# Reordering the experts of a GNN + mixture-of-experts kernel by their row counts, and moving the shared experts' pieces and the base addition with them

## The chip, the cores and the metric

The kernel runs on one core of one Trainium2 chip. The metric is the device time of one execution in microseconds (us). The kernel before was run three times: 761.85 us is the median (758.52 to 764.03). A profiled execution of its own is what all rows below come from.

The core has a matrix engine (TensorE, called PE in the profile), a vector engine (VectorE, DVE), an activation engine (ScalarE, ACT), a general engine (GpSimd, POOL) and a fifth one that only issues transfers and waits (SyncE, SP). Transfers run on 16 DMA engines. Each of these five executes its own instructions strictly in the order in which they are written; they meet through semaphores.

## The reference, cut to what matters

```python
x = x + gnn(layernorm(x), edges)          # 625 rows of 512; two products with batch norms
h = layernorm(x)                          # 625 x 512
shared = sum(swiglu(h, sWg[e], sWu[e], sWd[e]) for e in range(2))
probs = softmax(h @ Wr)                   # 64 experts
top_w, top_i = top_k(probs, 6)            # weights renormalised to 1
routed = sum(swiglu(h, Wg[e], Wu[e], Wd[e]) * gate[:, e:e+1] for e in range(64))
out = x + (shared + routed + h)
# swiglu(x, wg, wu, wd) = (silu(x @ wg) * (x @ wu)) @ wd, all three 512 x 512, float32
```

Each row goes to 6 of 64 experts, so an expert has some 59 rows on the mean. An expert's three matrices are 1024 KB each, 192 MB for all, and each has to be fetched once.

## The kernel before

The first 160 us or so hold the graph part, the layer norm and the routing. This document is about what follows: a loop over 64 **positions** j, one expert each.

**Which expert stands where.** Positions 0 to 5 hold experts 0 to 5 as they are (`FIXED = 6`), so that work can start before the counts are sorted. The others are sorted by their number of rows, greatest first. `RANK` (L62) says which rank stands at a position: in the kernel before positions 6 to 46 hold ranks 22 to 62, positions 47 to 62 ranks 6 to 21 (the fullest ones), position 63 rank 63. `CAPS` (L64) is 96 slots for ranks below 22 and 64 slots for the others; I call them **heavy** and **light**. `ROWS` (L63) is the number of rows that are really gathered: 96, 80, 64, 60, 56 or 52 by rank. On TensorE a heavy expert needs, beside the 64-slot tiles (L1460), a second set for the 32 slots above 64 (L1467).

**TensorE's iteration j** (from L1530): gate and up products of j; transposition of h of j-1 (L1497); transposition of the gathered rows of j+1 (L1453), which waits for gather j+1; the slot product of j+3, from which the row numbers come; the piece of a shared expert, if one stands at j; the down product of j-1. I call the time from one transposition of h to the next a step.

**Shared experts.** Their work is cut into 26 pieces: per expert 8 gate/up pieces (L1423, L1433) and 5 down pieces (L1444). Three are placed by hand; the other 23 are spread evenly over the positions in `free` (L335): 6 to 46 without 12 and 13. The last one comes at position 45. Two of SyncE's and ScalarE's tasks hang on them: the second shared expert's weights are fetched when the first one's pieces are done.

**Weights.** SyncE fetches the matrices in the order of use into a ring of 13 slots of 1 MB. A transfer is issued when the product that used the slot before has ended. From position 44 on gate and up matrices come in two parts.

**GpSimd's queue.** For each position it issues an indirect gather of the expert's rows (`gather`, L452; three buffers) and an indirect scatter that adds the result to `out` (`scatter`, L464; three buffers of y). A scatter waits for y, and for the landing of the scatter before it. For j below 50 the gather of position j+5 stands ahead of scatter j; from 50 on that of j+4. Behind scatter 58 (`BASE_AFTER`, L65) the rest of the gathers known by then is issued, one more than usual, and then `add_base` adds x_sb, which holds x, h and the shared experts' sum, to `out` in two transfers (L476). It waits for all shared pieces and for all scatters up to then, and the next scatter waits for its landing. ScalarE copies y of position j into its buffer (L675, L676, for heavy experts four copies more at L679) only when scatter j-3 has landed, and its other work of the loop is queued behind that copy.

Of the kernel before, what the change touches and what calls it, by code (L numbers as in the profile page):

```python
# [21 lines left out]
def gnn_moe_kernel(nc, x_in, src_in, dst_in, eps_in, W1, b1, g1, be1, W2, b2, g2, be2,  # L22
# [4 lines left out]
    E = Wg.shape[0]  # L27
# [30 lines left out]
    FIXED = 6  # L58
    NBIG = 22
    ROW_STEPS = [(0, CAP), (12, 80), (NBIG, BIG), (32, 60), (44, 56), (54, 52)]  # L60
    LAST = 1
    RANK = (list(range(FIXED)) + list(range(NBIG, E - LAST)) + list(range(FIXED, NBIG)) + list(range(E - LAST, E)))  # L62
    ROWS = [[r for a, r in ROW_STEPS if a <= rank][-1] for rank in RANK]  # L63
    CAPS = [CAP if rank < NBIG else BIG for rank in RANK]  # L64
    BASE_AFTER = 58  # L65
    NY = 3
    NEAR = 50
    NREP = 10
# [5 lines left out]
    with ctx:  # L74
# [256 lines left out]
        SPREAD = 8  # L331
        units = [(e, n) for e in range(NS) for n in range(NPIECE)]
        unit_at = {0: units[GAP]}
        late = units[GAP + 1:]
        free = [j for j in range(FIXED, FIXED + E - LAST - NBIG) if j not in (SPREAD + 4, SPREAD + 5)]  # L335
        unit_at.update({free[i * len(free) // len(late)]: u for i, u in enumerate(late)})
        AFTER = min(j for j in unit_at if j > SPREAD + 5)
        assert max(unit_at) < BASE_AFTER

# [4 lines left out]
        def _(sp):  # L344
# [13 lines left out]
            for i, (r, j) in enumerate(items):  # L358
# [17 lines left out]
                if j not in number:  # L376
                    if j == FIXED:
                        sp.wait_ge(s_sorted, 1)
                    number[j] = sp.value_load(order[0:1, RANK[j]:RANK[j] + 1], min_val=0, max_val=E - 1)
                if r == 2 and CAPS[j] == BIG:  # L380
# [23 lines left out]
        def _(pool):  # L404
# [51 lines left out]
            def scatter(j):  # L456

                pool.wait_ge(s_y, j + 1)
                if j >= 1:
                    pool.wait_ge(s_scat, 16 * j)  # L460
                if j == BASE_AFTER + 1:
                    pool.wait_ge(s_base, 32)
                pool.sem_inc(s_go, 1)
                g.indirect_dma_start(out=out,  # L464
                                     out_offset=bass.IndirectOffsetOnAxis(ap=idx_sb[0:ROWS[j], j:j + 1].bitcast(u32), axis=0),
                                     in_=ysb[j % NY][0:ROWS[j], :], in_offset=None, compute_op=ALU.add).then_inc(s_scat, 16)
# [4 lines left out]
            def add_base():  # L471

                pool.wait_ge(s_sy, NS * T)
                pool.wait_ge(s_scat, 16 * (BASE_AFTER + 1))
                for a, b in PARTS:
# [4 lines left out]
            for j in range(E):  # L480
# [3 lines left out]
                scatter(j)  # L484
                if j == BASE_AFTER:
                    for i in range(n, min(E, n + 1)):
# [222 lines left out]
        def _(dve):  # L709
# [256 lines left out]
            def load_order(e):  # L966
                if e == FIXED:
                    dve.wait_ge(s_sorted, 1)
                number = dve.value_load(order[0:1, RANK[e]:RANK[e] + 1], min_val=0, max_val=E - 1)
                at.append(bass.ds(number, 1))  # L970
# [646 lines left out]
```

## Time and profile before

| | us |
|---|---|
| median of 3 runs | 761.85 (758.52 to 764.03) |
| profiled execution, its time | 761.54 |
| its span, first to last instruction | 759.8 |
| outside the span | 1.7 |
| TensorE matmuls busy | 702.9 (93%) |
| TensorE weight loads busy | 475.0 (63%) |
| VectorE busy | 254.2 (33%) |
| ScalarE busy | 215.7 (28%) |
| GpSimd busy | 175.9 (23%) |
| moved by DMA | 236.33 MB, 311 GB/s on the mean of the span |

How to read it: spans are microseconds from the first instruction. A busy share is a mean over stages of different kinds; what a stage is worth has to be read in that stage. In the page's 40 slices (19 us each) TensorE is at nine tenths or more from the 12th to the 38th, and so are the DMA engines. A scatter or gather on GpSimd is busy for 1 to 1.5 us when it is issued, and lands some microseconds later; only the landing releases who waits for it.

### The profile page before, as it was taken

How to read it: one execution, taken by the hardware profiler on the slowest of the kernel's cores; microseconds unless marked ns; L12 is line 12 of the kernel's file. 1: busy time of each engine (PE TensorE's matmuls, PEld its weight loads, DVE VectorE, ACT ScalarE, POOL GpSimd, SP SyncE). 2: the span in 40 equal slices, each digit the busy share in tenths (PEclk: the TensorE clock that was granted, in tenths of full speed). 3: DMA queues.
4: the chain of work that ended last, by engine and by line, in shares of the span. 5: the costliest groups of instructions: out<-in, count | busy, mean ns of one | idle time of the engine just before them, and what ended most of it. 6: DMA issues, size and time to landing. Idle time of an engine off the chain costs nothing. (4 is left out here: it accounts for less than half of the span.)

```text
span 759.8 us, 17361 instructions
## 1 busy us (share of the span) xinstructions
PE 702.9 (93%) x6966; PEld 475.0 (63%) x6966; DVE 254.2 (33%) x794; ACT 215.7 (28%) x526; POOL 175.9 (23%) x157
## 2 busy tenths in 40 slices
PE   2689999889999999999999999999999999999971
PEld 2467776657766666555566666655567767777741
DVE  6965625975121442222121211212222222221000
ACT  5733412412332222212222222222122323333320
POOL 4000000021222222233222332233333333232212
PEclk9999999999999999999999999999999999999986
DMA  8925113336999999999999999999999999999962
GB/s 265 408 85 222 39 72 109 125 91 234 365 369 333 389 380 389 387 392 390 380 374 392 377 393 375 383 393 385 379 379 375 372 371 375 370 371 364 348 210 30
DMA packets 63024, 236.33 MB, mean 311 GB/s; under 512 B 6811, under 2 KB 6975, under 8 KB 51166
## 3 DMA queue, kind: packets, MB, share of 16 engines
q1 hardware_dynamic: 51764, 211.33, 72.8%
q0 software_dynamic: 10144, 20.56, 11.6%
q10 hardware_dynamic: 1034, 3.30, 1.2%
q8 instruction: 58, 0.95, 0.5%
q14 instruction: 24, 0.20, 0.1%
HBM read 222.32 MB, written 12.83 MB: 310 GB/s over the span
## 5 line engine op out<-in xcount | busy, mean ns | idle before, releaser
L464 POOL DMA_INDIRECT out<-ysb,idx_sb x64 | 97.0, 1516 | 276.0 <-issue 184.7
L1460 PE MATMUL ps<-ring,xT 128*64 128x256 f32 x1296 | 148.2, 380 | 0.5 <-DMA ring<-in_L_ffn_Wu 0.5
L452 POOL DMA_INDIRECT xg<-x_tab,idx_sb x64 | 68.0, 1063 | 296.4 <-DVE idx_sb L1017 179.0
L1460 PEld LDWEIGHTS ps<-ring,xT 128*64 128x64 f32 x1296 | 93.4, 137 | 47.7 <-issue 2.1
L1010 DVE TENSOR_REDUCE gates<-ps 128x1 f32<-128x3 f32 (+1 forms) x62 | 10.0, 161 | 333.9 <-PE ps L1368 333.2
L675 ACT ACTIVATE ysb<-ps 64x256 f32<-64x256 f32 x64 | 24.1, 377 | 204.3 <-PE ps L1460 197.4
L1460 PE MATMUL ps<-ring,hTj 128*64 128x256 f32 x624 | 77.7, 392 | 0.5 <-issue 0.5
L1460 PE MATMUL ps<-w,xT 128*64 128x256 f32 x608 | 69.7, 379 | 0.0
L978 DVE TENSOR_TENSOR onehot<-iotaAB,slotv 125x640 bf16<-125x640 f32 (+1 forms) x64 | 67.3, 1051 | 1.4 <-PE ps L1376 0.9
L1460 PEld LDWEIGHTS ps<-ring,hTj 128*64 128x64 f32 x624 | 42.0, 139 | 30.2 <-issue 13.6
L1460 PEld LDWEIGHTS ps<-w,xT 128*64 128x64 f32 x608 | 44.1, 137 | 21.5 <-issue 0.2
L665 ACT ACTIVATE hs<-ps 128x256 f32<-128x256 f32 (+1 forms) x64 | 26.9, 421 | 101.8 <-PE ps L1467 61.3
L669 ACT ACTIVATE hTj<-ps 128x256 f32<-128x256 f32 (+1 forms) x64 | 26.9, 420 | 88.5 <-PE ps L1497 88.5
L1460 PE MATMUL ps<-w,hTj 128*64 128x256 f32 x320 | 40.5, 397 | 2.1 <-ACT hTj L669 2.1
L1074 DVE SCALAR_TENSOR_TENSOR hs<-hs,gates,ps 128x256 f32<-128x256 f32 x64 | 30.5, 476 | 30.7 <-PE ps L1467 16.4
L1423 PE MATMUL ps<-xnT,sw 128*128 128x312 f32 (+1 forms) x128 | 37.6, 436 | 0.4 <-ACT lg L618 0.4
L1444 PE MATMUL ps<-sw,hsT 128*125 128x512 f32 x80 | 36.8, 603 | 0.0
L1433 PE MATMUL ps<-xnT,sw 128*128 128x312 f32 (+1 forms) x128 | 36.5, 427 | 0.0
L1270 PE MATMUL ps<-hT,w 128*128 128x313 f32 x128 | 34.1, 427 | 0.9 <-DVE hT L866 0.9
L1283 PE MATMUL ps<-r,w 128*128 128x313 f32 x128 | 34.1, 426 | 0.0
L1460 PEld LDWEIGHTS ps<-w,hTj 128*64 128x64 f32 x320 | 22.3, 140 | 15.7 <-issue 6.7
L1270 PEld LDWEIGHTS ps<-hT,w 128*128 128x128 f32 x128 | 24.2, 190 | 10.5 <-DVE hT L866 1.1
(245 smaller groups left out, 826.9 us busy)
## 6 DMA issues: line engine op xcount, KB each, us to landing
ring<-in_L_ffn_Wd SPq DMA_DIRECT2D x39, 1024.0 KB, 18.9
ring<-in_L_ffn_Wg SPq DMA_DIRECT2D x27, 1024.0 KB, 18.5
ring<-in_L_ffn_Wu SPq DMA_DIRECT2D x27, 1024.0 KB, 20.4
w<-in_L_ffn_Wd SPq DMA_DIRECT2D x20, 1024.0 KB, 20.3
w<-in_L_ffn_Wg SPq DMA_DIRECT2D x14, 1024.0 KB, 18.6
ring<-in_L_ffn_Wg SPq DMA_DIRECT2D x28, 512.0 KB, 16.8
w<-in_L_ffn_Wu SPq DMA_DIRECT2D x13, 1024.0 KB, 20.3
ring<-in_L_ffn_Wu SPq DMA_DIRECT2D x26, 512.0 KB, 15.7
```

The source lines that it names most:

```text
L452: g.indirect_dma_start(out=xg[j % NX][0:ROWS[j], :], out_offset=None, in_=x_tab, in_offset=bass.IndirectOffsetOnAxis(ap=idx_sb[0:ROWS[j], ...
L464: g.indirect_dma_start(out=out, out_offset=bass.IndirectOffsetOnAxis(ap=idx_sb[0:ROWS[j], j:j + 1].bitcast(u32), axis=0), in_=ysb[j % NY][ ...
L665: sc.activation(o, i, ACT.Silu).then_inc(s_silu, 1)
L669: sc.activation(hTj[:, 0:wide], ps[:, 2, 0:wide], ACT.Copy).then_inc(s_hc, 1)
L978: v.tensor_tensor(onehot[e % 2][:].rearrange("p t a c -> p t (a c)")[:, :, 0:n], iotaAB[0:P, :, :].rearrange("p a c -> p (a c)")[:, 0:n].u ...
L1074: last = v.scalar_tensor_tensor(o, o, ga, u, ALU.mult, ALU.mult)
L1270: last = t_.matmul(ps[:, q + h, 0:HALF], w1[buf][:, k, col:col + 128], halves(hT, k)[h], start=(k == 0), stop=(k == KD - 1))
L1283: last = t_.matmul(ps[:, q + h, 0:HALF], w2[k // KD][:, k % KD, col:col + 128], halves(r1, k)[h], start=(k == 0), stop=(k == KH - 1))
L1423: last = t_.matmul(ps[:, 5, 0:PART[h]], sw[0][:, k, f * 128:(f + 1) * 128], xnT[:, k, c0:c0 + PART[h]], start=(k == 0), stop=(k == KD - 1))
L1433: last = t_.matmul(ps[:, 6, 0:PART[h]], sw[1][:, k, f * 128:(f + 1) * 128], xnT[:, k, c0:c0 + PART[h]], start=(k == 0), stop=(k == KD - 1))
L1444: last = t_.matmul(ps[0:P, 5, :], hsT[:, k, t * P:(t + 1) * P], sw[2][:, k, :], start=(k == 0), stop=(k == KD - 1))
L1460: last = t_.matmul(ps[h * BIG:(h + 1) * BIG, bank, 0:AW], big(k), w[:, k, h * AW:(h + 1) * AW], start=(k == 0), stop=(k == KD - 1))
```

## The change

The experts now stand strictly in the order of their ranks. Positions 6 to 21, the 16 fullest of the sorted ones, are heavy; 22 to 63 are light. The 23 spread pieces of the shared experts go evenly over positions 22 to 56 (`NBIG` to `BASE_AFTER` - 1): they land at 22, 23, 25, 26, 28, 29 and so on, two positions of three, the last one at 55. The base is added behind scatter 57 instead of 58. The number of heavy and light experts, of pieces, gathers, scatters and weight transfers is the same, and so is every size.

```diff
     NBIG = 22
     ROW_STEPS = [(0, CAP), (12, 80), (NBIG, BIG), (32, 60), (44, 56), (54, 52)]
-    LAST = 1
-    RANK = (list(range(FIXED)) + list(range(NBIG, E - LAST)) + list(range(FIXED, NBIG)) + list(range(E - LAST, E)))
+    RANK = list(range(E))
     ROWS = [[r for a, r in ROW_STEPS if a <= rank][-1] for rank in RANK]
     CAPS = [CAP if rank < NBIG else BIG for rank in RANK]
-    BASE_AFTER = 58
+    BASE_AFTER = 57
...
-        free = [j for j in range(FIXED, FIXED + E - LAST - NBIG) if j not in (SPREAD + 4, SPREAD + 5)]
+        free = list(range(NBIG, BASE_AFTER))
         unit_at.update({free[i * len(free) // len(late)]: u for i, u in enumerate(late)})
```

GpSimd's queue around the base, in the kernel before, from the scatter of position 57 on (`xg` is the buffer of gathered rows, `ysb` that of y, `x_sb` the base; in brackets the semaphores that it waits for):

```order
L464 DMA out<-ysb_150,idx_sb 625x512 [waits y_ready,y_added]
L452 DMA xg_144<-x_tab,idx_sb 80x512 [waits index_ready,x_T]
L464 DMA out<-ysb_151,idx_sb 625x512 [waits y_ready,y_added]
L452 DMA xg_142<-x_tab,idx_sb 52x512 [waits index_ready,x_T]
L476 DMA out<-x_sb 112x5x512 [waits y_added,shared_added]
L476 DMA out<-x_sb 13x5x512
L464 DMA out<-ysb_152,idx_sb 625x512 [waits base_added,y_ready,y_added]
```

The same place in the changed kernel, from the scatter of position 56 on (its lines are numbered one lower):

```order
L463 DMA out<-ysb_152,idx_sb 625x512 [waits y_ready,y_added]
L451 DMA xg_143<-x_tab,idx_sb 52x512 [waits index_ready,x_T]
L463 DMA out<-ysb_150,idx_sb 625x512 [waits y_ready,y_added]
L451 DMA xg_144<-x_tab,idx_sb 52x512 [waits index_ready,x_T]
L475 DMA out<-x_sb 112x5x512 [waits y_added,shared_added]
L475 DMA out<-x_sb 13x5x512
L463 DMA out<-ysb_151,idx_sb 625x512 [waits base_added,y_ready,y_added]
L451 DMA xg_142<-x_tab,idx_sb 52x512 [waits index_ready,x_T]
L463 DMA out<-ysb_152,idx_sb 625x512 [waits y_ready,y_added]
```

The base stands one scatter earlier, and the last gather, that of position 63, has come to stand behind it and behind scatter 58. Six scatters follow the base instead of five.

TensorE's rows of iteration 62 and 63 in the changed kernel, where both experts are now light (`hs` is h, `hTj` its transposition, `xT` the transposed rows, `ring` and `w` slots of the weight ring):

```order
L1496 MATMUL ps<-ident,hs_148 128x128 [waits hT_copied,h_done]
L1452 MATMUL ps<-ident,xg_142 128x52 [waits xT_copied,x_gathered0]
L1452 MATMUL ps<-ident,xg_142 128x52 x3
L1459 MATMUL ps<-ring_163,hTj 64x256 [waits y_ready,hT_copied,ring_in5]
L1459 MATMUL ps<-ring_163,hTj 64x256 x7
L1459 MATMUL ps<-ring_164,xT_146 64x256 [waits ring_in6,silu_done,xT_copied]
L1459 MATMUL ps<-ring_164,xT_146 64x256 x7
L1459 MATMUL ps<-ring_165,xT_146 64x256 [waits ring_in7,h_done]
```

Position 63's transposition, which waits for its gather (`x_gathered0`), stands ahead of the down product of position 61, as it did before; what has moved is the gather on the other queue. The small tiles of L1467 that stood in these rows are gone from here and stand at positions 6 to 21.

## Rows read from the trace of the kernel before

**Rows 1.** Stretches: us, busy us and count per engine, granted clock, DMA share, GB/s
```profile
190.00:225.00 35.00, 34.54 (x562) 24.91 (x560) 7.20 (x25) 12.53 (x36) 9.53 (x8) 1.00 1.01 367
305.00:425.00 120.00, 120.00 (x927) 73.08 (x924) 25.45 (x78) 28.16 (x74) 33.96 (x28) 1.00 1.03 386
585.00:705.00 120.00, 116.96 (x2050) 86.46 (x2045) 30.96 (x86) 39.12 (x111) 36.32 (x25) 1.00 1.05 370
...
722.00:760.00 38.00, 17.00 (x156) 10.29 (x154) 1.13 (x3) 6.39 (x19) 7.20 (x5) 0.71 0.46 119
```

**Rows 2.** SyncE's waits, 225 to 305 us: total us, times, longest
```profile
SPq L379 <- PE ps L1460: 45.5, 9, 7.9
```

**Rows 3.** SyncE's waits, 545 to 720 us
```profile
SPq L386 <- PE ps L1467: 10.0, 7, 3.8
```

**Rows 4.** Timeline of TensorE, end: start us, us, instruction, count, idle before it
```profile
725.71 1.93 PE L1467 MATMUL ps<-ring,hTj 128*32 128x128 f32 x32 [3.08 <-DMA ring<-in_L_ffn_Wd]
727.57 3.68 PE L1460 MATMUL ps<-ring,hTj 128*64 128x256 f32 x16
...
734.68 0.55 PE L1497 MATMUL ps<-ident,hs 128*128 128x128 f32 x3
...
738.74 0.44 PE L1497 MATMUL ps<-ident,hs 128*128 128x128 f32 x2
```

**Rows 5.** Timeline of ScalarE, its last instruction
```profile
745.20 0.38 ACT L676 ACTIVATE ysb<-ps 64x256 f32<-64x256 f32 x1
```

**Rows 6.** Timeline of GpSimd: scatters of positions 49, 58, 59, 60, 63
```profile
620.33 1.44 POOL L464 DMA_INDIRECT out<-ysb,idx_sb  x1 [0.43 <-issue]
...
703.15 1.40 POOL L464 DMA_INDIRECT out<-ysb,idx_sb  x1 [5.65 <-DMA out<-ysb,idx_sb]
...
730.53 1.54 POOL L464 DMA_INDIRECT out<-ysb,idx_sb  x1 [16.30 <-issue]
738.25 1.44 POOL L464 DMA_INDIRECT out<-ysb,idx_sb  x1 [6.18 <-DMA out<-ysb,idx_sb]
...
753.85 1.43 POOL L464 DMA_INDIRECT out<-ysb,idx_sb  x1 [3.37 <-issue]
```

**Rows 7.** Timeline of TensorE: where steps begin (L1497), and the extra-tile products
```profile
217.60 0.55 PE L1497 MATMUL ps<-ident,hs 128*128 128x128 f32 x3
...
225.12 0.55 PE L1497 MATMUL ps<-ident,hs 128*128 128x128 f32 x3
...
253.77 0.44 PE L1497 MATMUL ps<-ident,hs 128*128 128x128 f32 x2
...
264.38 0.44 PE L1497 MATMUL ps<-ident,hs 128*128 128x128 f32 x2
...
282.28 0.88 PE L1398 MATMUL ps<-diag,ones_f 64*128 64x64 f32 x6
...
311.63 0.44 PE L1497 MATMUL ps<-ident,hs 128*128 128x128 f32 x2
...
321.47 0.44 PE L1497 MATMUL ps<-ident,hs 128*128 128x128 f32 x2
...
327.77 0.44 PE L1497 MATMUL ps<-ident,hs 128*128 128x128 f32 x2
...
606.53 0.55 PE L1497 MATMUL ps<-ident,hs 128*128 128x128 f32 x3
...
615.95 0.55 PE L1497 MATMUL ps<-ident,hs 128*128 128x128 f32 x3
```

**Rows 8.** Scatters of 56 rows (L464), 440 to 527 us: first and last start
```profile
L464 POOL DMA_INDIRECT out<-ysb,idx_sb x10: 1444/1445/1445, 444.6 to 518.8; - x10
```

**Rows 9.** Scatters of 52 rows (L464), 527 to 576 us
```profile
L464 POOL DMA_INDIRECT out<-ysb,idx_sb x7: 1438/1444/1445, 527.1 to 574.8; - x7
```

**Rows 10.** The base (L476): from issue to landing
```profile
DMA to landing us min/median/max: 14.9/15.6/16.2
```

**Rows 11.** Gathers (L452), 250 to 760 us: from issue to landing
```profile
DMA to landing us min/median/max: 6.1/7.1/8.3
```

## Prediction

> **What bounds the kernel now.** I began with the table of stretches [rows 1]: TensorE (PE) is busy in them almost throughout, and so are the DMA engines, with a share of 1.01 to 1.05 at 367 to 386 GB/s. Two resources are at their limit. SyncE's waits tell who leads. In 225 to 305 us it stands 45.5 us waiting for PE to free a slot [rows 2], so the ring of weights is full; from 545 to 720 us such a wait comes to 10.0 us [rows 3], so the ring is nearly empty and the transfers have become late. PE pays for that once, with 3.08 us at 725.71, and then runs at the lower of its two clocks (1.2 GHz instead of 2.4) for a while: 16 matmuls take 3.68 us [rows 4], and the granted clock of 722 to 760 us is 0.71 on the mean [rows 1].
>
> But PE does not end the kernel. The last rows of ScalarE copy the last expert's result at 745.20 [rows 5], and its scatter starts only at 753.85 [rows 6]. GpSimd's timeline shows why. Scatters go one after another, each after the landing of the one before. Behind the scatter of 703.15 the base (x plus shared experts) is added, and nothing is scattered until 730.53. Five scatters remain (positions 59 to 63), and they end the program: 759.8 - 753.85 = 5.95 us behind the start of the last. So the question is when the last scatter starts, and three chains compete for it: PE, weights, scatters.
>
> **The steps of PE.** I measure from one transposition of h (L1497) to the next. Light step: 327.77 - 321.47 = 6.30. With a gate/up piece: 264.38 - 253.77 = 10.61, so 4.31 for the piece. With a down piece: 321.47 - 311.63 = 9.84, so 3.54. Heavy: 615.95 - 606.53 = 9.42. The step from heavy to light: 225.12 - 217.60 = 7.52 [rows 7].
>
> **What the change does to PE.** It adds and removes no work; 16 heavy positions go ahead of 41 light ones, and the same 23 pieces stand at 22 to 55. Up to 217.60 both are alike. From there: 16 heavy steps 150.7; the extra-tile products at step 12, 0.9 [rows 7]; two leaving steps 15.04, one with a gate/up piece 4.31; 28 light steps 176.4 with 12 gate/up (51.7) and 7 down pieces (24.8). Position 50's transposition starts at 641.5, against 615.95 in before. Behind it stand 12 light steps (75.6), 3 down pieces (10.6) and 4.06 (738.74 - 734.68): position 63's transposition could start at 731.8, against 738.74. PE alone would thus gain 7.0 us, its waits for weights.
>
> **Weights.** An expert is 3.15 MB. At 9.42 us a heavy expert asks for 334 GB/s; at 190 to 225 us, where the heavy positions 1 to 5 run, all queues together moved 367 GB/s and PE was busy for 34.54 of 35.00 us [rows 1]. The middle then takes (220.5 + 91.4)/35 = 8.9 us a position instead of (258.3 + 91.4)/41 = 8.5, so the ring drains slower; the last seven at 6.30 drain it fast. The bytes are the same and the rate is near its limit in both orders, so I expect the last weights where they are now, 735 to 742, with PE's waits only at positions 61 to 63. Cost of this part where the scatters decide: nothing. Its cover is the scatter chain; without it, up to 10 us of PE time would show.
>
> **Scatters.** Up to position 49 the gather of j+5 stands ahead of scatter j on GpSimd's queue, so scatter 49 starts 620.33 - 615.95 = 4.4 us behind position 50's transposition [rows 6, 7]. After: 641.5 + 4.4 = 645.9. From there each waits for the landing before it. With 56 rows a scatter comes each (518.8 - 444.6)/9 = 8.25 us, with 52 rows each (574.8 - 527.1)/6 = 7.95 [rows 8, 9]. Five and three of these: scatter 57 starts at 645.9 + 41.3 + 23.9 = 711.1, while its y is there since 700 (transposition of h at 731.8 - 4.06 - 5 x 6.30 = 696.2, then some 3.5 us for transpositions, down and copies). In the seven positions without pieces PE takes 6.30 a step and the chain 7.95: the lag cannot be worked off. Now scatter 58, the one ahead of the base, starts at 703.15, because heavy positions at 9.42 leave the chain room to catch up. That is the core: the base is put one position earlier and yet comes 8 us later.
>
> **The base, and one scatter more behind it.** Now 730.53 - 703.15 = 27.4 us pass from the scatter ahead of the base to the one behind it [rows 6]. Scatter 58 then starts at 738.5. Here a rule speaks against this size: the base, 625 x 512 x 4 bytes = 1.28 MB, took 14.9 and 16.2 us from issue to landing beside the weight stream [rows 10]. The Trainium skill ("DMA: Bandwidth & Descriptors", Anatomy of one DMA) fits a DMA as about 2.0 us plus bytes over 436 GB/s, which would make 4.9 us and a sum some 14 us lower. The row wins in the sum, for the weights stream on in this window in both orders.
>
> Behind the base six scatters remain, not five. The first gap was 7.7 us with weights still landing, the others (753.85 - 738.25)/3 = 5.2 on the mean [rows 6]. The weights now end about when scatter 58 starts, so for its gap I take 6.2, nearer to the quiet end (bounds 5.2 and 7.7), and 4.9 for each of the four others (bounds 4.5 and 5.2; one of the three may have held a stall of its own): scatter 63 starts at 738.5 + 25.8 = 764.3. To the span's end 5.95, and outside the span 761.54 - 759.8 = 1.74: **772.0 us**, against 761.54 for the profiled run and a median of 761.85.
>
> **A gather behind the base.** With the base at 58 all gathers are ahead of it. At 57 gather 63 comes behind scatter 58: issued at 738.5 + 1.7 = 740.2, landed within 4 us (the scatters then come every 5) or within 7.1, the median under load [rows 11]: 744 to 747.3. On PE x's transposition for 63 stands ahead of down(61), so PE idles from about 722 until then, and restarts at the lower clock. In before 745.58 - 725.71 = 19.9 us passed from such a restart to the last copy; without the small tiles of two heavy down products (1.93 for the one at the lower clock, half of it for the other) and the copies that go with them (about 1 us, an estimate: four more, a little shorter than the 0.38 of the last row) [rows 4, 5] some 15.9. The last y is ready at 760 to 763, the slot of scatter 63 is 764.3. It costs nothing, but its cover is 1 to 4 us thin.
>
> **Rivals.**
> (a) The scatter chain with its lag, as summed: 772; own range 767 to 778. Chance 0.55.
> (b) No lag: the chain keeps pace with PE, scatter 57 starts when its y is there (700), base and six scatters follow: 772.0 - 11.1 = 760.9, or partly so, up to 768. For it: from 527 to 575 us light scatters came every 7.95 us. Against: the seven last light positions ask for one every 6.30, and position 49 starts with a lag of some 7 us. At the Trainium skill's 4.9 us for the base the sum would be some 758, also within 1%; the trace does not agree with it. Chance 0.28.
> (c) Faster: the end is PE's. If the last scatter waited for its own y, the 7.0 us of PE would count: 754.5. It decides only if scatter 63's slot falls ahead of 747 (754.5 less 5.95 and 1.74), that is, base and gather done by 720; 27.4 us from scatter to scatter across the base speak against it. Chance 0.05.
> (d) Gather 63 lands late, or PE stays at the lower clock through down(61), both products of 63 and two down products: 4 to 10 us beyond the slot, 774 to 782. Chance 0.12.
>
> **Numbers.** Prediction 772. Range 763 to 778: it leaves out the lower half of (b), (c) and the upper part of (d). About 1% (7.6 us) is what a measurement of this kernel can tell from no change. Slower by over 1% means above 769.5: most of (a) and all of (d), 0.61. Within: 0.34. Faster: 0.05.
>
> **What would show it.** Heavy steps at 9.4 from 217.6 on; position 50's transposition near 641; SyncE waiting for PE through the heavy stage; scatters back to back up to 57, starting near 711; the base near 719; the next scatter near 738, the last near 764; PE idle some 20 us ahead of down(61). I would be wrong if scatter 57 starts before 704, if the base lands in under 12 us, or if PE waits for weights before position 57.

## Result and profile after

| | before | changed |
|---|---|---|
| median of runs, us | 761.07 (758.52 to 764.03, 4 runs) | 770.64 (769.88 to 772.66, 4 runs) |
| the same kernels again | 761.16 (757.73 to 766.47, 23 runs) | 769.16 (766.87 to 771.42, 6 runs) |
| span of the profiled run, us | 759.8 | 768.8 |
| first transposition of h, us | 179.44 | 182.94 |
| last scatter starts, us | 753.85 | 762.97 |

The ratio to the kernel before is 1.0123 [1.0086, 1.016], and 1.0105 [1.0065, 1.0145] when measured again. The change costs 8 to 9.6 us.

The page of the changed kernel, part 1:

```profile
PE 704.6 (92%) x6966; PEld 475.8 (62%) x6966; DVE 253.7 (33%) x794; ACT 216.1 (28%) x526; POOL 174.9 (23%) x157
```

The stretches (columns as in [rows 1]: the window, its length, then the busy time of PE, PEld, DVE, ACT, POOL, the granted clock, DMA share and GB/s):

```profile
190.00:225.00 35.00, 34.76 (x623) 25.91 (x620) 10.73 (x28) 10.94 (x30) 10.60 (x7) 1.00 1.03 354
585.00:705.00 120.00, 120.00 (x949) 73.00 (x947) 25.39 (x78) 28.29 (x75) 33.52 (x29) 1.00 1.04 383
722.00:760.00 38.00, 15.85 (x112) 9.58 (x107) 0.96 (x2) 4.54 (x12) 8.25 (x6) 0.73 0.51 136
```

PE works without a gap in 585 to 705 us, where light experts stand now. Behind 722 us it is busy for 15.85 of 38.00, little less than the 17.00 of before [rows 1], so the end has to be read from the other engines.

The waits of SyncE in 545 to 720 us, answering to [rows 3], where such a wait came to 10.0 us:

```profile
SPq L378 <- PE ps L1459: 79.1, 18, 6.8
```

The waits of PE in 180 to 770 us:

```profile
PE ps L1452 <- DMA xg<-x_tab,idx_sb: 19.0, 1, 19.0
PE ps L1459 <- ACT hTj L668: 0.9, 1, 0.9
```

The first view says that the ring of weights stayed full for long: SyncE waited for PE, not PE for a transfer. The second has no wait for weights at all, where [rows 4] had one of 3.08 us at 725.71. The 19.0 us are the gather of position 63; the last weights land while PE stands in this wait, at 739.5. PE's timeline (ends of steps at L1496, the gathered rows' transposition at L1452, down products at L1459):

```profile
182.94 0.55 PE L1496 MATMUL ps<-ident,hs 128*128 128x128 f32 x3
...
644.31 0.44 PE L1496 MATMUL ps<-ident,hs 128*128 128x128 f32 x2
...
724.15 0.44 PE L1496 MATMUL ps<-ident,hs 128*128 128x128 f32 x2
743.55 0.66 PE L1452 MATMUL ps<-ident,xg 52*128 52x52 f32 x4 [18.96 <-DMA xg<-x_tab,idx_sb]
744.14 3.68 PE L1459 MATMUL ps<-ring,hTj 128*64 128x256 f32 x16
```

ScalarE's copies of y, of position 57 and of the last position (the latter answers to [rows 5]):

```profile
702.33 0.38 ACT L675 ACTIVATE ysb<-ps 64x256 f32<-64x256 f32 x1
...
758.70 0.38 ACT L675 ACTIVATE ysb<-ps 64x256 f32<-64x256 f32 x1
```

GpSimd's timeline, answering to [rows 6]: the scatters of positions 49, 56 and 57, the base, the scatters of 58 to 63, and gather 63:

```profile
647.73 1.44 POOL L463 DMA_INDIRECT out<-ysb,idx_sb  x1 [0.30 <-issue]
...
702.14 1.43 POOL L463 DMA_INDIRECT out<-ysb,idx_sb  x1 [5.61 <-DMA out<-ysb,idx_sb]
...
709.68 1.42 POOL L463 DMA_INDIRECT out<-ysb,idx_sb  x1 [4.84 <-issue]
...
717.03 2.52 POOL L475 DMA_DIRECT2D out<-x_sb  x2 [4.67 <-DMA out<-ysb,idx_sb]
738.70 1.55 POOL L463 DMA_INDIRECT out<-ysb,idx_sb  x1 [19.15 <-issue]
740.55 0.99 POOL L451 DMA_INDIRECT xg<-x_tab,idx_sb  x1 [0.30 <-issue]
743.39 1.45 POOL L463 DMA_INDIRECT out<-ysb,idx_sb  x1 [1.85 <-DMA out<-ysb,idx_sb]
747.97 1.43 POOL L463 DMA_INDIRECT out<-ysb,idx_sb  x1 [3.13 <-issue]
752.50 1.41 POOL L463 DMA_INDIRECT out<-ysb,idx_sb  x1 [3.10 <-DMA out<-ysb,idx_sb]
758.40 1.42 POOL L463 DMA_INDIRECT out<-ysb,idx_sb  x1 [4.49 <-issue]
762.97 1.42 POOL L463 DMA_INDIRECT out<-ysb,idx_sb  x1 [3.15 <-DMA out<-ysb,idx_sb]
```

The base from issue to landing, against 14.9/15.6/16.2 in [rows 10]:

```profile
DMA to landing us min/median/max: 17.0/17.7/18.4
```

Scatter 57's y is copied at 702.33 + 0.38 = 702.7, its scatter starts 7.0 us later, at 709.68, behind a scatter that started at 702.14. The last y is there at 759.1 and waits 3.9 us for its turn at 762.97. So the scatter chain sets the end, and not PE.

**Which difference is the change's.** The first h is transposed at 179.44 in before and at 182.94 here, in a part that the change doesn't touch. This row and the issue of the base's first transfer in before:

```profile
179.44 0.55 PE L1497 MATMUL ps<-ident,hs 128*128 128x128 f32 x3
...
711.36 1.54 POOL L476 DMA_DIRECT2D out<-x_sb  x1 [5.36 <-DMA out<-ysb,idx_sb]
```

Over the 14 profiles of this study the first transposition lies between 177.8 and 184.0 us, with no tie to a kernel. I therefore count from it. The last scatter starts 753.85 - 179.44 = 574.4 us behind it in before, and 580.0 in the changed kernel, 5.6 more. The second profile of the changed kernel (its first transposition at 179.55, as in before) has its last scatter at 759.32, 579.8 behind, and a span of 765.1, 5.3 over before's. Where the 5.6 us come in, all counted from the first transposition:

| | before | changed | more |
|---|---|---|---|
| base issued | 531.9 | 534.1 | 2.2 |
| base issued to next scatter | 19.2 | 21.7 | 2.5 |
| that scatter to the last one | 23.3 (4 gaps) | 24.3 (5 gaps) | 1.0 |

The rows add up to 5.6 before rounding.

### The profile page after: what moved, and what is told of

It reads as the page before. It is cut to its first block and busy times, and to the rows that moved or that the text cites. A ratio compares the mean times of both kernels' runs of the same rounds, so it can differ in the third digit from the quotient of the medians.

```text
span 768.8 us, 17361 instructions
## 1 busy us (share of the span) xinstructions
PE 704.6 (92%) x6966; PEld 475.8 (62%) x6966; DVE 253.7 (33%) x794; ACT 216.1 (28%) x526; POOL 174.9 (23%) x157
## 5 line engine op out<-in xcount | busy, mean ns | idle before, releaser
L451 POOL DMA_INDIRECT xg<-x_tab,idx_sb x64 | 72.1, 1126 | 387.0 <-DVE idx_sb L1016 221.1
L1459 PE MATMUL ps<-ring,xT 128*64 128x256 f32 x1296 | 150.5, 384 | 0.0
L463 POOL DMA_INDIRECT out<-ysb,idx_sb x64 | 91.9, 1436 | 196.6 <-issue 148.9
L1459 PEld LDWEIGHTS ps<-ring,xT 128*64 128x64 f32 x1296 | 94.5, 139 | 48.3 <-issue 3.3
L1459 PE MATMUL ps<-ring,hTj 128*64 128x256 f32 x624 | 77.7, 392 | 0.1
L1459 PE MATMUL ps<-w,xT 128*64 128x256 f32 x608 | 69.7, 379 | 0.0
L1459 PEld LDWEIGHTS ps<-ring,hTj 128*64 128x64 f32 x624 | 42.2, 139 | 28.3 <-issue 11.7
L1459 PEld LDWEIGHTS ps<-w,xT 128*64 128x64 f32 x608 | 43.7, 137 | 21.9
L1452 PE MATMUL ps<-ident,xg 96*128 96x96 f32 (+5 forms) x256 | 30.2, 239 | 19.2 <-DMA xg<-x_tab,idx_sb 19.2
L1459 PE MATMUL ps<-w,hTj 128*64 128x256 f32 x320 | 38.9, 385 | 1.5 <-ACT hTj L668 0.9
L1452 PEld LDWEIGHTS ps<-ident,xg 96*128 96x128 f32 (+5 forms) x256 | 22.8, 141 | 26.8 <-DMA xg<-x_tab,idx_sb 19.9
L1269 PE MATMUL ps<-hT,w 128*128 128x313 f32 x128 | 35.8, 442 | 0.8 <-DVE hT L865 0.8
## 6 DMA issues: line engine op xcount, KB each, us to landing
w<-in_L_ffn_Wd SPq DMA_DIRECT2D x20, 1024.0 KB, 15.8
ring<-in_L_ffn_Wg SPq DMA_DIRECT2D x28, 512.0 KB, 14.4
ring<-in_L_ffn_Wu SPq DMA_DIRECT2D x26, 512.0 KB, 15.9
```

Source lines behind the costliest of these rows:

```text
L451: g.indirect_dma_start(out=xg[j % NX][0:ROWS[j], :], out_offset=None, in_=x_tab, in_offset=bass.IndirectOffsetOnAxis(ap=idx_sb[0:ROWS[j], ...
L463: g.indirect_dma_start(out=out, out_offset=bass.IndirectOffsetOnAxis(ap=idx_sb[0:ROWS[j], j:j + 1].bitcast(u32), axis=0), in_=ysb[j % NY][ ...
L1269: last = t_.matmul(ps[:, q + h, 0:HALF], w1[buf][:, k, col:col + 128], halves(hT, k)[h], start=(k == 0), stop=(k == KD - 1))
L1452: last = t_.transpose(ps[:, 4, k * rows:(k + 1) * rows], xg[h][0:rows, k * 128:(k + 1) * 128], ident[0:rows, 0:rows])
L1459: last = t_.matmul(ps[h * BIG:(h + 1) * BIG, bank, 0:AW], big(k), w[:, k, h * AW:(h + 1) * AW], start=(k == 0), stop=(k == KD - 1))
```

## Experiments

Theory T: light positions at the end ask for a scatter every 6.3 us, the chain gives one each 7.4 to 8.3, so it falls behind, and then the base and all that is behind it lie in full on the path. Rivals: R1, the place of the base makes the loss; R2, gather 63 behind the base and PE's restart at the lower clock make it; R3, the weights or the DMA engines. Below, "from h" is counted from the profile's first transposition of h; ratios are to the kernel before.

**The new order with the base at its old place**; the pieces stay where the changed kernel has them, at 22 to 55:

```diff
-    BASE_AFTER = 57
+    BASE_AFTER = 58
-        free = list(range(NBIG, BASE_AFTER))
+        free = list(range(NBIG, 57))
```


> The changed kernel with the base put back behind scatter 58; the pieces stay at 22 to 55. Theory of the scatter chain: the base comes one loaded scatter later (7.8 us in the changed kernel), and one scatter less stands behind it (4.6 us, as the gaps behind the base there): the last scatter starts some 3 us later, time 773 to 774.5, and gather 63 is ahead of the base, so TensorE does not idle before down(61) for its rows. Rival, the base's new place is what makes the changed kernel slow: time falls back to 761 to 764.

Measured: 768.66 us (4 runs), 1.0102 [1.0053, 1.0151]; last scatter 579.7 from h, as in the changed kernel. It is neither the 773 to 774.5 of the theory nor the 761 to 764 of the rival. GpSimd's timeline around the base:

```profile
716.64 1.43 POOL L463 DMA_INDIRECT out<-ysb,idx_sb  x1 [4.81 <-issue]
...
726.44 2.51 POOL L475 DMA_DIRECT2D out<-x_sb  x2 [7.10 <-issue]
741.26 1.55 POOL L463 DMA_INDIRECT out<-ysb,idx_sb  x1 [12.32 <-issue]
```

The base is issued 9.4 us later, but it takes 24.6 us from scatter to scatter instead of 29.0, since the weights land until 736.1 here and leave its last 4.1 us (to 740.2) alone. Later and shorter cancel.

**The base alone**, in the kernel before:

```diff
-    BASE_AFTER = 58
+    BASE_AFTER = 57
```


> The kernel before with the base alone moved, from behind scatter 58 to behind scatter 57. Theory: scatter 57 starts at 694.8 there, scatter 58 some 27.4 to 29 us later at 722 to 724, then two loaded gaps of 7.7, and three quiet ones of 4.7: last scatter at 752 to 755, time 759.5 to 763, the same as before within 1%. Rival, gather 63 behind the base leaves TensorE without rows until 731 and at the lower clock: y of 63 ready at 752 to 756, time 762 to 765; the two lie close, and the last scatter's releaser in the profile tells them apart. If the base's place were the cause of the whole 9 us, the time would be about 770.

Measured: 761.76 us (10 runs), 1.0007 [0.9982, 1.0033]; from scatter 57 to 58 26.2 us, the last scatter 571.5 from h. These two answer R1: in neither order does a place one scatter earlier or later change the time by more than the runs can tell (in before's order the last scatter of the profile is 2.9 us earlier from h, the median is not lower). The new order, with its pieces at 22 to 55, costs about 1%; how much of this is the experts and how much the pieces, these two don't tell. The last experiment puts the pieces back, and the time rises.

**The changed kernel without the base:**

```diff
-                if j == BASE_AFTER + 1:
-                    pool.wait_ge(s_base, 32)
...
-                    add_base()
...
-            sp.wait_ge(s_base, 32)
```


> The changed kernel without the base addition and the waits for it; its output lacks x, h and the shared experts' part. Theory: the chain of scatters then runs on from 709.7 at 7.8 us each until the weights end near 736, and 4.7 after: last scatter at 748 to 751, time 755 to 759, so 12 to 15 us less than the changed kernel, and scatters back to back to the end. Rival, TensorE or the weights set the end in the changed kernel: under 4 us less.

Measured: 763.93 us (10 runs), 1.0053 [1.0033, 1.0073]. The chain did what was expected, and its last scatter starts at 747.66, 563.8 from h. The y of position 60 is there at 722.5, 11.3 us ahead of its scatter:

```profile
722.07 0.38 ACT L671 ACTIVATE ysb<-ps 64x256 f32<-64x256 f32 x1
...
733.74 1.44 POOL L460 DMA_INDIRECT out<-ysb,idx_sb  x1 [6.45 <-DMA out<-ysb,idx_sb]
```

But the time was too high: the span ends 15.6 us behind that scatter instead of 5.8. The last wait of SyncE in this kernel, against 2.0 us in the changed one:

```profile
SPq L73 <- PEq L73: 11.6, 1, 11.6
```

This is the close of the program, not work: GpSimd's closing drain lasts 10.52 us here and 1.0 there. So this kernel's time can't price the base; its chain can.

**The kernel before without the base**, the same lines removed:

> The kernel before without the base addition and its waits; its output lacks x, h and the shared experts' part. Theory: TensorE and the weights then set the end, as the heavy experts come last: y of 63 ready at 739 to 745, time 749 to 754, so only 8 to 12 us less than before, against 12 to 15 for the same edit on the changed kernel. Rival, the chain of scatters sets the end here too: last scatter starts when the one before it has landed.

Measured: 761.16 us (10 runs), 0.9993 [0.9967, 1.002], with the same 11.6 us at the close, so above the 749 to 754 that were expected. Last scatter 562.3 from h. GpSimd's timeline, positions 60 to 63:

```profile
724.36 1.43 POOL L461 DMA_INDIRECT out<-ysb,idx_sb  x1 [7.95 <-ACT ysb L675]
733.94 1.41 POOL L461 DMA_INDIRECT out<-ysb,idx_sb  x1 [8.16 <-issue]
741.28 1.43 POOL L461 DMA_INDIRECT out<-ysb,idx_sb  x1 [5.92 <-ACT ysb L675]
746.25 1.46 POOL L461 DMA_INDIRECT out<-ysb,idx_sb  x1 [3.53 <-DMA out<-ysb,idx_sb]
```

In this order four of the last six scatters wait for their y from ScalarE: those of positions 57 to 62 start 0.8 to 1.1 us behind it, so the chain has room. In the changed order without the base the scatters of 57 to 62 start 5.7 to 11.3 us behind their y. The two last scatters lie only 563.84 - 562.26 = 1.6 us apart. With the base they lie 5.6 apart: it costs 580.03 - 563.84 = 16.2 us in the changed order and 574.41 - 562.26 = 12.2 in before's. Some 4 of the 5.6 us come from the base meeting a chain without room, 1.6 from the chain itself. These are single profiles: in before's order scatter 57 starts between 512.0 and 515.4 from h in five of them, in the changed order between 526.4 and 526.7 in those whose queues are alike up to there. The split can thus be off by some 3 us, but not its sign: each of the two profiles of before's order with the base (574.4, and 571.5 with the base alone moved) against each of the two without it ahead (562.3, and 561.1 further down) gives 9.2 to 13.3 us for the base, the same in the changed order (579.7 to 580.0 against 563.8 and 563.9) 15.8 to 16.2. With the experiment on the pieces, at the end, this pair is the main support for T.

**All gathers ahead of the base:**

```diff
-                    for i in range(n, min(E, n + 1)):
+                    for i in range(n, E):
-                    n = min(E, n + 1)
+                    n = E
```


> The changed kernel with gather 63 put ahead of the base. Theory: the last y had 3.9 us to spare in the changed kernel, so nothing is gained, 769.5 to 771.5; the wait of 19 us for the gathered rows is gone from TensorE's rows, and it waits for ScalarE's copy of y instead, which waits for scatter 58. Rival, the restart of TensorE at the lower clock sets the end: 3 us or more less, 767 or below.

Measured: 766.91 us (5 runs), 1.0098 [1.0058, 1.0138]; last scatter 578.4 from h. PE's wait for the gather is gone, the last y is ready at 749.1, 9.2 us ahead of its scatter, and yet the last scatters come at their pace:

```profile
734.16 1.55 POOL L463 DMA_INDIRECT out<-ysb,idx_sb  x1 [17.32 <-DMA out<-x_sb]
...
758.29 1.43 POOL L463 DMA_INDIRECT out<-ysb,idx_sb  x1 [2.96 <-issue]
```

By its median alone this run would speak for R2, whose range was 767 or below. The chain decides against it: with the last y there 9.2 us early, PE can't set the end. The 1.6 us that the edit gives (580.0 - 578.4) lie mostly in the gap across the base, 27.6 us instead of 29.0. Its span is 4.4 us shorter, 764.4, but 3.0 of these are its first part (first transposition at 179.9). PE, no longer held by the gather, now waits for weights twice, at 724 to 732:

```profile
PE ps L1459 <- DMA ring<-in_L_ffn_Wu: 2.9, 1, 2.9
PE ps L1459 <- DMA ring<-in_L_ffn_Wg: 2.9, 1, 2.9
```

**The base behind all scatters**, in the kernel before, and in the same way in the changed one (there from 57, with the pieces left at 22 to 56):

```diff
-    BASE_AFTER = 58
+    BASE_AFTER = E - 1
...
             pool.wait_ge(s_ov, 1)
+            pool.wait_ge(s_base, 32)
```


> The kernel before with the base put behind the last scatter, where the weights have landed. Theory: the weights get back the some 1.7 MB of transfers that the base took from them between 711 and 731 us (some 5 us), TensorE ends at 739 to 745, scatter 63 starts with it at 741 to 746, lands in 3.9, and the base then takes 5 to 9 us on quiet engines instead of 27: time 753 to 760. The Trainium skill (DMA: Bandwidth & Descriptors, Anatomy of one DMA) would put the base at about 4.9 us, the lower part of this; rival, it takes its 15 to 18 us there too, as a cost of its own and not of its company: 765 to 770.

> The changed kernel with the base behind the last scatter. Theory: chain without base as in the run without it, last scatter at 748 to 751, landed 3.9 later, then 5 to 9 us for the base: time 760 to 766. Rival, the base costs 15 to 18 us there too: 772 or more.

Measured: 766.34 us (8 runs), 1.0078 [1.005, 1.0105], and 768.87 (4 runs), 1.0105 [1.0065, 1.0145]. The theory missed by 6 to 13 us and by 3 to 9 us. The first time lies in the rival's range of 765 to 770, but the base did not take the rival's 15 to 18 us. The last scatters start 561.1 and 563.9 from h, as without a base, but the base then costs more than expected: in the kernel before the last scatter starts at 744.13 and has landed at 747.7, and the base is issued at 751.18, 3.5 us later, and its transfers take 9.3 and 10.4 us to land:

```profile
744.13 1.46 POOL L464 DMA_INDIRECT out<-ysb,idx_sb  x1 [3.39 <-DMA out<-ysb,idx_sb]
751.18 2.49 POOL L476 DMA_DIRECT2D out<-x_sb  x2 [5.59 <-issue]
```

In the kernel before the base costs the chain 12.2 us beside the weights, and 14.8 (747.7 to 762.5) alone; in the changed kernel, without room, the two places come to the same within 1.3 us (767.0 - 182.4 = 584.6 against 585.9 from h to the end).

**Scatters ahead of gathers from position 22 on:**

```diff
-    NEAR = 50
+    NEAR = NBIG
```


> The changed kernel with the gathers one position less ahead of the scatters from position 22 on instead of from 50 on (NEAR = NBIG). Theory: scatters of the middle start one step of TensorE earlier, the chain comes to position 50 with less lag (4 to 6 us instead of 9), and scatter 57 starts when its y is there or up to 3 us behind, at 703 to 706 instead of 709.7: time 764 to 768. Rival, the lag comes from the seven positions without pieces alone (7.8 us a scatter against 6.3 a step): no change, 769.5 to 771.5.

Measured: 766.08 us (5 runs), 1.0083 [1.0048, 1.0118]; last scatter 578.8 from h. Scatter 49 starts 459.7 from h instead of 464.8, 5.1 earlier, but scatter 57 at 525.6 instead of 526.7:

```profile
695.79 1.58 POOL L463 DMA_INDIRECT out<-ysb,idx_sb  x1 [5.00 <-DVE idx_sb L1014]
703.47 1.44 POOL L463 DMA_INDIRECT out<-ysb,idx_sb  x1 [4.83 <-issue]
```

The y of 57 is there at 697.6, 5.8 us ahead, while the scatters of 49, 51, 52 and 54 start 0.9 us behind theirs. So the lag is not carried in from position 49; it is made in the last positions before the base, where PE takes 6.3 us a step. The changed kernel itself shows the same: its lag falls from 6.0 us at position 49 to 2.6 at 54, as long as pieces stand there, and grows again to 7.0 at 57. Of the 3.7 to 6.7 us that the edit was to bring at scatter 57, 1.1 came. The median lies in the theory's 764 to 768 all the same; of the profiled span, 6.2 us shorter than the changed kernel's, 5.1 are the first part, which the edit doesn't touch.

**The changed kernel again**, unaltered, beside the later ones:

> The changed kernel, unaltered, timed again beside the others. In its first profile the first transposition of h came 3.5 us later than in the kernel before, in a part that the change does not touch, and in the ten profiles so far it lies anywhere between 177.8 and 184.0. Theory: from that transposition to the end the changed kernel takes 585 to 587 us, against 580.4 for the kernel before; median 767 to 771.

Measured: 769.16 us (6 runs), 1.0105 [1.0065, 1.0145], span 765.1, of which 585.6 from h to the end, both as expected.

**Base behind scatter 57 and all gathers ahead of it, in the kernel before:**

```diff
-    BASE_AFTER = 58
+    BASE_AFTER = 57
-                    for i in range(n, min(E, n + 1)):
+                    for i in range(n, E):
-                    n = min(E, n + 1)
+                    n = E
```


> The kernel before with the base behind scatter 57 and all gathers ahead of it. With the base alone moved the stretch from the first transposition of h to the end was 577.5 us, 2.9 less than before, with TensorE waiting for gather 63 near 718. Theory: that wait is gone, the chain of scatters is as it was, 576 to 578 us for the stretch, median 758 to 762. Rival, the gathers ahead push the base back: 580 or more.

Measured: 765.64 us (12 runs), 1.0041 [1.001, 1.0072]. The base waits behind a gather whose indices aren't made yet:

```profile
696.55 1.41 POOL L464 DMA_INDIRECT out<-ysb,idx_sb  x1 [4.66 <-ACT ysb L679]
...
710.57 0.97 POOL L452 DMA_INDIRECT xg<-x_tab,idx_sb  x1 [8.21 <-DVE idx_sb L1015]
711.55 2.61 POOL L476 DMA_DIRECT2D out<-x_sb  x2
732.15 1.55 POOL L464 DMA_INDIRECT out<-ysb,idx_sb  x1 [17.99 <-issue]
```

From scatter to scatter 35.6 us instead of 26.2, and the rival named in the expectation holds: 584.1 us from the first transposition to the end. In the changed order the last gather waited only 1.50 us for its indices, so there the same edit was harmless.

**A tenth of the base**, in the changed kernel (the first transfer, 1.15 MB, is left out):

```diff
-                for a, b in PARTS:
+                for a, b in PARTS[1:]:
-                    pool.wait_ge(s_base, 32)
+                    pool.wait_ge(s_base, 16)
-            sp.wait_ge(s_base, 32)
+            sp.wait_ge(s_base, 16)
```


> The changed kernel with only the second, small transfer of the base (13 partitions, 130 KB); most rows of the output lack x, h and the shared experts' part. If the gap from the scatter ahead of the base to the one behind it goes by bytes, it falls from 29.0 to some 11 to 14 us (7.5 for a scatter, 1.7 of waits, 2 to 5 for the transfer); if it is a fixed cost of a direct accumulating transfer beside the weights, it stays above 20. GpSimd's last drain took 10.5 us in the two kernels without a base and 1 us in all with one; if any direct transfer late in the program prevents that, it is 1 us here.

Measured: 759.56 us (10 runs), 0.9977 [0.9949, 1.0006]; last scatter 571.2 from h.

```profile
706.84 1.42 POOL L463 DMA_INDIRECT out<-ysb,idx_sb  x1 [4.70 <-issue]
...
714.47 1.03 POOL L475 DMA_DIRECT2D out<-x_sb  x1 [4.94 <-DMA out<-ysb,idx_sb]
723.01 1.53 POOL L463 DMA_INDIRECT out<-ysb,idx_sb  x1 [7.51 <-DMA out<-x_sb]
```

With 130 KB the gap is 16.2 us instead of 29.0, so 12.8 us of the gap go with the larger transfer under load. The rest is two waits for a landing that the small transfer costs too: 7.6 us from scatter 57 to the issue and 8.5 from the issue to scatter 58, where a plain gap between scatters is 7.5. It fell between the two expectations. 12.8 us less in the gap became 8.9 less at the last scatter.

**Pieces early again**, in the changed order, so that heavy steps carry them:

```diff
-        free = list(range(NBIG, BASE_AFTER))
+        free = [j for j in range(FIXED, 47) if j not in (SPREAD + 4, SPREAD + 5)]
```


> The changed kernel with the pieces where the kernel before has them (6 to 45), so that positions 46 to 63 are light steps without a piece. Theory: heavy steps with pieces are too slow for the weights, the ring stands full and transfers are lost; the light tail then runs at the pace of the weights, some 8.7 us a step, the scatters keep up with it and have no lag, the base starts 5 to 10 us earlier than in the changed kernel, TensorE waits for weights from about position 50 on: 761 to 767. Rival, the lag grows with 18 steps of 6.3 us instead of 7, and the last scatter comes later: above 772.

Measured: 789.2 us (4 runs), 1.037 [1.0316, 1.0424]; last scatter 599.6 from h. The middle stretch, and PE's waits for weights in the ring from 180 us on:

```profile
225.00:425.00 200.00, 199.28 (x2822) 138.76 (x2817) 56.31 (x183) 58.44 (x167) 49.35 (x36) 1.00 0.93 324
```

```profile
PE ps L1459 <- DMA ring<-in_L_ffn_Wu: 7.4, 5, 3.6
PE ps L1459 <- DMA ring<-in_L_ffn_Wg: 3.6, 4, 1.9
```

The copies of y of positions 49 and 57, and their scatters:

```profile
650.14 0.38 ACT L675 ACTIVATE ysb<-ps 64x256 f32<-64x256 f32 x1
664.90 1.44 POOL L463 DMA_INDIRECT out<-ysb,idx_sb  x1 [5.36 <-ACT ysb L675]
...
714.85 0.38 ACT L675 ACTIVATE ysb<-ps 64x256 f32<-64x256 f32 x1
726.90 1.42 POOL L463 DMA_INDIRECT out<-ysb,idx_sb  x1 [4.73 <-issue]
```

I had expected 761 to 767; the rival's time, above 772, held, and so did its mechanism. Of the 19.6 us by which the last scatter is later than in the changed kernel, 17.6 are there at scatter 49 already (482.4 from h instead of 464.8). The releaser named for scatter 49 is a copy that ends at 664.9, that of position 51; its own y had long been there. Position 50's transposition of h comes 9.2 us later, since three pieces more stand ahead of it, and PE has not waited for weights in 225 to 653 us. The other 8.4 us are lag: scatter 49 starts 14.4 us behind its y instead of 6.0, after four steps of 6.3 us without a piece in which the chain gave a scatter each 7.4 to 8.4. In these four steps the lag grew from 8.3 to 14.4 us. From 49 to 57 the chain goes on without waiting for any y, 62.0 us as in the changed kernel. This is T at work over a longer row of fast steps.

The weights are late too, but they are not what it loses most by. While heavy steps carry pieces PE is the bound, the ring is full, and the DMA engines drop to a share of 0.93 (1.03 in the same window of the changed kernel). What they didn't carry then is missed at the end: the last weights land at 764.0 instead of 739.5, and PE waits for weights from about position 52 on. Yet the y of 57 is there at 715.2, 11.7 us ahead of its scatter. On the chain the late weights show behind the base, where the five gaps take 26.8 us instead of 24.3. So R3 accounts for a small part of this loss, and for none of the changed kernel's, where PE waits for no weights and the engines' share in 585 to 705 us is 1.04. In both orders the chain is slower while the weights stream: in the changed one its scatters stand 7.4 to 8.3 us apart beside them, and mostly 4.5 to 4.7 behind the last weights.

## Why the prediction was right, and where it was not

The time was right: 772.0 forecast, 770.64 and 769.16 measured, inside 763 to 778, and the mechanism is rival (a), the scatter chain with its lag. The terms, counted from the first transposition where it matters:

| term | forecast | measured | error |
|---|---|---|---|
| first transposition (taken as before) | 179.4 | 182.9 | +3.5 |
| from it to position 50's | 462.1 | 461.4 | -0.7 |
| to scatter 49 | 4.4 | 3.4 | -1.0 |
| scatters 49 to 57 | 65.2 | 62.0 | -3.2 |
| across the base | 27.4 | 29.0 | +1.6 |
| five gaps behind it | 25.8 | 24.3 | -1.5 |
| to the end of the program | 7.7 | 7.5 | -0.2 |

- **PE's steps**: right. Built from single steps of before, 462 us came out within 0.7.
- **Scatters up to 57**: mis-sized. They came each 7.75 us, not 8.25 and 7.95, and the lag was 7.0 us where 11 was expected. The chain worked off more of its lag than at the forecast pace while pieces stood at 50 to 55 (6.0 us at position 49, 2.6 at 54); the steps without pieces then made it again, as the run with scatters ahead of gathers shows too. Why the chain is faster here than in [rows 8] and [rows 9] is open.
- **"The base is put one position earlier and yet comes 8 us later"**: direction right, size wrong. From the first transposition the scatter ahead of the base starts at 526.7 instead of 523.7, 3.0 us later and not 8, and the base is issued 2.2 us later. The missing 5 us are the errors of the three rows above: PE's steps, the start of scatter 49, and most of all the chain taken too slow.
- **Base and gaps**: the gap was to be that of before, since the weights stream on in both. They do, until 738.2 and 739.5, beyond the landing of the base's second transfer at 729.5 and 736.3, and still the gap grew by 1.6: 0.9 less up to the issue, 1.1 more from there to the landing, 1.4 more from the landing to the next scatter. Why is open. Behind the base the weights are done sooner (0.8 us behind the start of the first scatter, in before 7.7), and the five gaps took 1.5 less than forecast. At the estimate of 4.9 us by the Trainium skill ("DMA: Bandwidth & Descriptors", Anatomy of one DMA: about 2.0 us plus bytes over 436 GB/s) the gap would have been some 13 us shorter. The trace doesn't agree: 17.0 to 18.4 us beside the weights, and 9.3 to 10.4 where nothing else runs.
- **Weights**: a wait was forecast that did not come, "with PE's waits only at positions 61 to 63". The last weights landed at 739.5, inside 735 to 742, but PE waited for none, because it stood in the wait for gather 63 from 724.6 to 743.6 while they landed. The prediction had both waits and did not put them together. With the gather ahead of the base PE did wait for weights at position 63, twice 2.9 us. The ring drained later than in before, as SyncE's 79.1 us of waiting in 545 to 720 us show. It cost the sum nothing, since the scatters decide.
- **Gather 63**: right within 1 us. PE idled 18.96 us until 743.55 (forecast 744 to 747.3), the last y came at 759.1 (forecast 760 to 763), 3.9 us ahead of its turn (forecast 1 to 4). With the gather moved ahead the cover grew to 9.2 us and the chain kept its gaps.
- **Rivals**: (b), no lag, needed scatter 57 at its y; it started 7.0 us behind. (c), a faster kernel, needed the base done by 720; it landed at 736.3. (d) missed its threshold by 3.9 us.

Without its first row the sum is 5.0 us too long; a first part that was 3.5 us later in this profile covered most of that. The second profile, which starts like before's, has a span of 765.1 where the sum had 770.3. What made the forecast hold was the mechanism and its sign; that it came within 1.4 us is partly chance.

What stays open: from the first transposition to the end the profiles differ by 5.2 to 5.5 us, the medians by 8 to 9.6. No row tells where the rest lies. One hint: of the five profiles in before's order the kernel before itself is the latest at scatter 57 (515.4 from h, the others 512.0 to 514.9), and the one with the base alone moved takes 577.5 us from h to the end instead of 580.4 at the same median. The profile of before may be a slow one of its kind.

## What to carry to other kernels

A serial chain at the end (here: each scatter-add waits for the one before) must be read against the pace of what feeds it. Slow steps at the end looked like the thing to move away, yet they gave the chain room to take in a 1.28 MB transfer; with fast steps there it cost 16.2 us instead of 12.2. With the pieces early, four fast steps in a row made the chain fall back by 6.1 us more. When one piece of such a chain is priced by leaving it out, look at the program's close as well: it can change by more than what is measured.

## What the runs showed that I had not expected

- **The close.** With no direct transfer on GpSimd's queue late in the program its closing drain lasted 10.5 us, in both orders; with one, even of 130 KB, about 1 us (the same last wait of SyncE is 11.6 against 1.9 to 2.0 us). Why, the runs don't tell.
- **A transfer of 1.28 MB that adds into memory** took 14.9 to 18.4 us beside the weight stream and 9.3 to 10.4 alone, and was issued only 3.5 us behind the landing that it waited for when it stood last. 130 KB still took 7.6 us beside the weights.
- **The same transfer later was cheaper** in the changed order: 24.6 us from scatter to scatter instead of 29.0, as the weights ended while it ran. That it started later cost as much.
